# Half-row score products, a router folded into two earlier products, and a first normalization applied after an fp32 projection

### What is the reference?

```python
h = _L0_tok_ref(x, ...)                      # patch embedding, 64 images x 196 patches x 192
h = jnp.concatenate([broadcast(cls_tok), h], axis=1)
h = h + _L0_attn_ref(_layernorm(h, axis=-1), W_qkv, b_qkv, W_out, b_out)
h = h + _L0_ffn_ref(_layernorm(h, axis=-1), switch_w, switch_b, w1, b1, w2, b2)
# attention: qkv = x @ W_qkv + b_qkv; q, k rotated by cos and sin;
#            ctx = softmax(q k^T / 4) v per head; out = ctx @ W_out + b_out
# router:    probs = softmax(x @ switch_w + switch_b); expert = argmax; capacity 1.25 N / E, kept by largest prob
# expert:    gelu(x @ w1[e] + b1[e]) @ w2[e] + b2[e], times the largest prob
```

### What does the change do?

Five things are altered in the steps over images. (1) A score product now covers the 64 rows of one head (`r = slice(64 * i, 64 * i + 64)`) in place of 128 rows with zeros in one half. `kms` loses that half, one piece covers two heads and all queries or keys, both banks of a pair are filled in one piece, and `exps` and `largest` read both banks in one instruction of twice the size, six times a step in place of twelve. (2) The embedded rows are turned as fp32 without the norm's factor and multiplied in fp32 by `wq32` (`normed`, two fp32 products in place of five fp16 ones). GpSimd writes the standard deviation beside the row, where it meets the bias, and the factor `rstd1` is applied in `rotate` and in the copies of `values`. (3) The router's weights are folded: `wsw` joins the product for the values, and `wout @ wsw`, made once at the start, joins `context_out`, so that `turned` and `logits` and their copies are gone; `near` and `lga` carry and add the two parts. (4) Copies move: VectorE now takes all of `keys` (ScalarE took half), ScalarE takes `queries2`. (5) The lists of all engines are put in a new order.

```diff
...
-                        pool.tensor_tensor(rstd1[:, :], mve[:, 0, :], mhalf[:, :], ALU.pow).then_inc(S["ln1_rstd"], 1)
+                        wait(pool, S["near"], a - 1)
+                        carried(pool)
+                        pool.tensor_tensor(rstd1[:, p, :], mve[:, 0, :], mhalf[:, :], ALU.pow).then_inc(S["ln1_rstd"], 1)
+                        pool.wait_ge(S["ln1_rstd"], a + 1)
+                        wait(pool, S["t1_ps"], a - 1)
+                        carried(pool)
+                        pool.tensor_tensor(hx[:, p, :, D], mve[:, 0, :], rstd1[:, p, :], ALU.mult).then_inc(S["ln1_std"], 1)
...
-                def scaled_high():
-                    if on_a:
-                        act.wait_ge(S["ln1_rstd"], a + 1)
-                        act.wait_ge(S["ho"], 2 * (a + 1))
-                        wait(act, S["t1_ps"], a)
-                        for t in range(2):
-                            act.activation(s1[:, t, 0, 0:D], hx[:, p, t, :], ACT.Copy, scale=rstd1[:, t:t + 1]).then_inc(S["s1_hi"], 1)
-                        act.wait_ge(S["s1_hi"], 3 * a + 2)
-                        act.activation(s1[:, :, 1, D:256], s1[:, :, 0, P:D], ACT.Copy).then_inc(S["s1_hi"], 1)
-
                 def arrived():
                     if on_a:
                         act.wait_ge(S["t1_ps"], a + 1)
                         wait(act, S["v_ps"], a - 1)
-                        act.activation(t1[:, p, :, 0:TOK], half6[:, :, 0:TOK], ACT.Copy).then_inc(S["t1_cp"], 1)
+                        act.activation(t1[:, p, :, 0:TOK], full6[:, :, 0:TOK], ACT.Copy).then_inc(S["t1_cp"], 1)
...
                 def exps(u):
                     if on_c:
-                        g, kt = u // 2, u % 2
-                        act.wait_ge(S["st_ps"], 12 * c + u + 1)
-                        wait(act, S["ctx_ps"], 3 * (c - 1) + g // 2 + 1)
-                        act.activation(pt[:, kt, 2 * g:2 * g + 2, :].rearrange("p c n -> p (c n)"), ps[:, 2 + u % 2, 0:2 * TOK],
-                                       ACT.Exp, scale=HD ** -0.5).then_inc(S["exp"], 1)
+                        act.wait_ge(S["st_ps"], 6 * c + u + 1)
+                        wait(act, S["ctx_ps"], 3 * (c - 1) + u // 2 + 1)
+                        act.activation(pt[:, :, 2 * u:2 * u + 2, :].rearrange("p k c n -> p c k n"),
+                                       ps[:, 2:4, 0:2 * TOK].rearrange("p c (k n) -> p c k n", k=2), ACT.Exp, scale=HD ** -0.5).then_inc(S["exp"], 1)
...
-                def keys(u):
-                    if on_m:
-                        act.wait_ge(S["k_ps"], 2 * m + u + 1)
-                        wait(act, S["st_ps"], 12 * (m - 1))
-                        act.activation(kms[0:64, p, 3 * u:3 * u + 3, 0, 0:TOK], half6[0:64, 0:3, 0:TOK], ACT.Copy).then_inc(S["k_cpa"], 1)
+                def queries2(u):
+                    if on_c:
+                        act.wait_ge(S["q2_ps"], 2 * c + u + 1)
+                        wait(act, S["st_ps"], 6 * c)
+                        act.activation(q2t[:, 3 * u:3 * u + 3, 0:TOK], half7[:, 0:3, 0:TOK], ACT.Copy).then_inc(S["q2_cp"], 1)
 
                 def values():
                     if on_m:
                         act.wait_ge(S["v_ps"], m + 1)
                         wait(act, S["ctx_ps"], 3 * (m - 1))
-                        act.activation(va[:, p, :, :, 0:HD], ps[:, 4, 0:2 * D].rearrange("p (t h r) -> p t h r", t=2, r=HD),
-                                       ACT.Copy).then_inc(S["v_cp"], 1)
+                        both = ps[:, 4, 0:2 * (D + EXPERTS)].rearrange("p (t c) -> p t c", t=2)
+                        act.wait_ge(S["ln1_rstd"], m + 1)
+                        for t in range(2):
+                            act.activation(va[:, p, t, :, 0:HD], both[:, t, EXPERTS:].rearrange("p (h r) -> p h r", r=HD), ACT.Copy,
+                                           scale=rstd1[:, p, t:t + 1]).then_inc(S["v_cp"], 1)
+                        wait(act, S["lga"], m - 1)
+                        act.activation(near[:, p, :, :], both[:, :, 0:EXPERTS], ACT.Copy).then_inc(S["near"], 1)
...
+            pe.wait_ge(S["wot"], 2)
+            pe.wait_ge(S["wcent"], 4)
+            for i, n in enumerate((P, 65)):
+                o = ps[0:n, 2, 256 + i * EXPERTS:256 + (i + 1) * EXPERTS]
+                pe.matmul(o, wot[:, 0, i * P:i * P + n], wq32[:, 0, W_SW:W_V], start=True, stop=False)
+                pe.matmul(o, wot[0:64, 1, i * P:i * P + n], wq32[0:64, 1, W_SW:W_V], start=False, stop=True).then_inc(S["wo_sw"], 1)
...
-            def stacked(o, q, t, c, n):
-
-                for i, (a, w) in enumerate(((0, 0), (0, 1), (1, 0), (2, 2), (3, 3))):
-                    last = pe.matmul(o, t1[:, q, a, t * P:(t + 1) * P], wst[:, w, c:c + n], start=(i == 0), stop=(i == 4))
-                return last
+            def normed(o, q, t, c, n):
+
+                pe.matmul(o, t1[:, q, 0, t * P:(t + 1) * P], wq32[:, 0, c:c + n], start=True, stop=False)
+                return pe.matmul(o, t1[0:65, q, 1, t * P:(t + 1) * P], wq32[0:65, 1, c:c + n], start=False, stop=True)
...
                 def scores_t(u):
                     if on_c:
-                        g, kt = u // 2, u % 2
-                        pe.wait_ge(S["q2_cp"], 2 * c + (1 if g < 3 else 2))
-                        wait(pe, S["exp"], 12 * c + u - 1)
-                        for i in range(2):
-                            last = pe.matmul(ps[:, 2 + u % 2, i * TOK:(i + 1) * TOK], kms[:, 1 - p, g, i, kt * P:(kt + 1) * P],
-                                             q2t[:, g, 0:TOK], start=True, stop=True)
+                        pe.wait_ge(S["q2_cp"], 2 * c + (1 if u < 3 else 2))
+                        wait(pe, S["exp"], 6 * c + u)
+                        for kt in range(2):
+                            for i in range(2):
+                                r = slice(64 * i, 64 * i + 64)
+                                last = pe.matmul(ps[:, 2 + i, kt * TOK:(kt + 1) * TOK], kms[r, 1 - p, u, kt * P:(kt + 1) * P], q2t[r, u, 0:TOK],
+                                                 start=True, stop=True)
                         last.then_inc(S["st_ps"], 1)
...
-                        q, g = u // 6, u % 6
                         pe.wait_ge(S["q_cp"], 2 * m + (1 if u < 3 else 2))
-                        wait(pe, S["s_max"], 12 * m + u - 1)
-                        pe.matmul(ps[:, u % 2, 0:2 * TOK], qt[:, g, q * P:(q + 1) * P], kms[:, p, g, :, 0:TOK], start=True, stop=True).then_inc(S["s_ps"], 1)
+                        wait(pe, S["s_max"], 6 * m + u)
+                        for q in range(2):
+                            for i in range(2):
+                                r = slice(64 * i, 64 * i + 64)
+                                last = pe.matmul(ps[:, i, q * TOK:(q + 1) * TOK], qt[r, u, q * P:(q + 1) * P], kms[r, p, u, 0:TOK], start=True, stop=True)
+                        last.then_inc(S["s_ps"], 1)
...
                 def arrive():
                     if on_a:
-                        pe.wait_ge(S["s1_lo"], 2 * (a + 1))
-                        pe.wait_ge(S["s1_hi"], 3 * (a + 1))
+                        pe.wait_ge(S["ho"], 2 * (a + 1))
+                        pe.wait_ge(S["ln1_std"], a + 1)
                         wait(pe, S["q_cp"], 2 * (a - 1))
-                        for t, n in enumerate((P, REST2)):
-                            for c, src in enumerate((s1[0:n, t, 0, 0:P], s1[0:n, t, 1, 0:P], s1[0:n, t, 1, P:256], s1[0:n, t, 0, P:256])):
-                                last = pe.transpose(half6[:, c, t * P:t * P + n], src, idh[0:n, 0:n])
-                        last.then_inc(S["t1_ps"], 1)
-
-
-                def turned():
+                        turn_full(hx[:, p, :, :], full6).then_inc(S["t1_ps"], 1)
+
+
+                def prefix():
...
                 keys(0)
                 scores_t(0)
+                keys(1)
+                project(0)
+                queries(0)
+                scores_t(1)
                 queries2(1)
-                scores_t(1)
-                project(0)
+                queries(1)
+                maxima(0)
                 scores_t(2)
-                keys(1)
+                weighted(0)
+                maxima(1)
                 scores_t(3)
-                turned()
+                project(1)
                 scores_t(4)
-                scores_t(5)
-                weighted(0)
-                queries(0)
-                scores_t(6)
-                project(1)
-                queries(1)
-                scores_t(7)
-                maxima(0)
-                maxima(1)
-                scores_t(8)
+                maxima(2)
                 arrive()
-                scores_t(9)
-                maxima(2)
                 weighted(1)
                 maxima(3)
-                scores_t(10)
-                scores_t(11)
+                scores_t(5)
+                embed(0)
                 maxima(4)
-                embed(0)
+                weighted(2)
+                embed(1)
```

(161 more changed lines are left out.)

159 lines of the change are left out of this document (59 added, 100 removed).

### What does the profiler show before the change?

How to read it: one execution, slowest core, us unless ns; L and a number is a source line. 1 busy time by engine, 2 the same in 40 slices (tenths; PEclk the granted TensorE clock), 3 DMA queues, 4 the chain that set the end, 5 groups by cost and what they waited for, 6 DMA issues and landing times.

```text
span 2032.6 us, 67165 instructions
## 1 busy us (share of the span) xinstructions
PE 1788.2 (88%) x19494; PEld 1462.2 (72%) x19495; DVE 1610.4 (79%) x4636; ACT 1284.5 (63%) x2724; POOL 1332.5 (66%) x2244
## 2 busy tenths in 40 slices
PE   2479999999999999999999999998711399999998
PEld 2458787878787777778787878776411299988997
DVE  4578999999999999999999999997338666665664
ACT  0157777676767676777777676765222277766765
POOL 4356767676767677676767676763258467776775
PEclk9779999999999999999999999998555599999999
DMA  6022222231222222222222121210044111111110
GB/s 139 22 55 55 66 50 70 48 72 48 69 50 65 55 61 59 57 63 54 65 50 69 48 72 48 69 35 25 10 136 126 48 49 55 56 51 50 52 54 25
DMA packets 129558, 119.51 MB, mean 59 GB/s; under 512 B 11180, under 2 KB 123087, under 8 KB 129365
## 3 DMA queue, kind: packets, MB, share of 16 engines
q1 hardware_dynamic: 117102, 97.36, 20.2%
q0 software_dynamic: 12384, 21.21, 3.0%
HBM read 87.40 MB, written 35.59 MB: 61 GB/s over the span
## 4 chain that ended last, share of the span: by engine, by line
PE 83%; issue 6%; DVE 5%; DMA 2%; POOL 1%; ACT 1%; SPq 1%; POOLq 0%; DVEq 0%; ACTq 0%
PE ps L626 13%; PE ps L1401 9%; PE ps L1417 8%; PE ps L602 8%; PE ps L668 7%; PE ps L734 7%; PE ps L653 7%; PE ps L609 6%; PE ps L693 2%; PE ps L694 2%; PE ps L678 2%; PE ps L775 2%; PE ps L755 2%; PE ps L774 1%; DMA gb<-in_gr_dram 1%
## 5 line engine op out<-in xcount | busy, mean ns | idle before, releaser
L971 DVE TENSOR_REDUCE mx<-ps 128x2 f32<-128x394 f32 x768 | 410.4, 554 | 28.2 <-PE ps L734 27.9
L484 ACT ACTIVATE pt<-ps 128x394 f32<-128x394 f32 x768 | 356.1, 494 | 75.0 <-PE ps L653 69.0
L626 PE MATMUL ps<-wfs,xs 121*128 121x193 f16 x3072 | 307.3, 251 | 14.1 <-DVE xs L925 12.2
L385 POOL TENSOR_TENSOR qks<-qk,qks 128x192 f16<-128x192 f32 x256 | 154.3, 623 | 225.8 <-ACT qks L510 225.8
L626 PEld LDWEIGHTS ps<-wfs,xs 121*128 121x128 f16 x3072 | 271.9, 99 | 25.5 <-issue 14.6
L653 PE MATMUL ps<-q2t,kms 128*128 128x197 f16 x1536 | 247.5, 249 | 9.0 <-ACT pt L484 2.2
L734 PE MATMUL ps<-kms,qt 128*128 128x394 f16 x768 | 237.8, 337 | 4.9 <-DVE mx L971 4.8
L1526 DVE TENSOR_TENSOR hl<-hf,hh 128x512 f16<-128x512 f32 x171 | 119.0, 696 | 154.3 <-ACT hh L1323 154.3
L1401 PE MATMUL ps<-xt,w1s 128*128 128x256 f16 x1710 | 200.6, 276 | 1.8 <-issue 1.8
L602 PE MATMUL ps<-wst,t 128*128 128x384 f16 (+1 forms) x1280 | 190.9, 288 | 5.0 <-DVE rb L977 4.9
L1294 POOL DMA_INDIRECT out_dram<-orow,xr x114 | 146.7, 1287 | 65.1 <-issue 51.6
(11 more groups left out here) (245 smaller groups left out, 4554.5 us busy)
## 6 DMA issues: line engine op xcount, KB each, us to landing
xb<-in_xt_dram SPq DMA_DIRECT2D x64, 741.1 KB
xr<-records SPq DMA_DIRECT2D x57, 196.0 KB, 2.5
hp<-hx SPq DMA_DIRECT2D x64, 96.0 KB
hr<-hp SPq DMA_DIRECT2D x64, 96.0 KB
f<-in_L_ffn_w_dram SPq DMA_DIRECT2D x8, 576.0 KB
wr<-in_wr_dram SPq DMA_DIRECT2D x1, 3630.0 KB
hp<-hx SPq DMA_DIRECT2D x64, 51.0 KB
hr<-hp SPq DMA_DIRECT2D x64, 51.0 KB
```

Of the source, the lines that this page charges most:

```text
L385: pool.tensor_tensor(qks[:, 1 - p, t, HEADS * w:HEADS * (w + 1), 1 + w, :], src[:, w, :, :], hi[:, w, :, :], ALU.subtract).then_inc(S["qk_ ...
L484: act.activation(pt[:, kt, 2 * g:2 * g + 2, :].rearrange("p c n -> p (c n)"), ps[:, 2 + u % 2, 0:2 * TOK], ACT.Exp, scale=HD ** -0.5).then ...
L626: last = pe.matmul(ps[:, 6, t * 256:t * 256 + D + 1], xs[:, a, k, t * P:(t + 1) * P], wfs[:, w, k, :], start=(k == 0 and j == 0), stop=(k ...
L971: dve.tensor_reduce(mx[:, q, 2 * g:2 * g + 2], ps[:, u % 2, 0:2 * TOK].rearrange("p (b n) -> p b n", b=2), AX.X, ALU.max).then_inc(S["s_ma ...
```

### How long did it take before?

| | |
|---|---|
| time, median of 3 runs | 2028.04 us (2026.45 to 2033.26) |
| profiled execution, its own time | 2034.42 us |
| span of its profile | 2032.6 us |
| TensorE matmul busy, whole span | 1788.2 us (88%) |
| VectorE busy | 1610.4 us (79%) |
| ScalarE busy | 1284.5 us (63%) |
| GpSimd busy | 1332.5 us (66%) |
| mean granted TensorE clock | 0.935 of full |

### Did it help?

Run time went up by 5.5%.

The changed kernel takes 2143.82 us (2131.89 to 2149.14) where the kernel before took 2030.65 us on the same chip: a ratio of 1.0548, interval 1.0496 to 1.06. It is 5% slower; faster was forecast. The whole loss lies in the steps over images: from the first `squares` product to the last they take 1405.5 us where they took 1294.5, while the experts, whose code is the same, take 394 us in place of 401 (first to last product of `w1s`). A step, measured from one `squares` product to the next between 320 and 1120 us, takes 22.79 us on the mean, where it took 20.60.

A forecast was written before the change was run, and what follows sets the result against it. TensorE was taken to bound the image steps: cheaper scores brought it to 18.9 us, 0.5 of new waits to 19.4, 1.2 less over 67 steps, 80 us; predicted 1947 us, 1890 to 2000 in 8 of 10 cases.

The forecast's parts named there:

- TensorE bounds the steps: Steps over images: TensorE sets their time, busy 494 of 500 us at full clock, VectorE 460, ScalarE 367.
- The prices of the products: TensorE, per step: router's products 1.17 us and transposes about 0.35 go; projection rises from 2.6 to 4.1; score products cost 4.3.
- halves side by side: Score products on TensorE: two using different array halves and banks run together, taking off 1.4 to 2.0 us a step.
- the first failed step: TensorE, per step: 0.5 us of new waits, as scores wait for both banks and ScalarE's square separates the first two exponentials.
- the forecast gain of 1.2 us a step: Steps over images: 19.4 us each, 1.2 less than before, over 67 steps 80 us.
- The second failed step: GpSimd's list in its new order: the prediction gave it no term.
- VectorE was to fall by 2.2 us a step: VectorE, per step: two copies, the image's low halves and six fixed costs of maxima go, 18.9 us to about 17.
- The strongest way to the other side: Steps: halves do not overlap, TensorE's sum is nil, one-deep handover costs 0.4 us a step: 2055 us; chance of slower 0.11.

### Why the change made the kernel slower, and the prediction wrong

The main cause of the measured outcome is one moved line in GpSimd's list, not the new products. The change put GpSimd's share of the pixel subtraction at the head of its step, where it meets VectorE's share. Both read two tensors from SBUF, and VectorE's took 3.09 us in place of about 0.96 in every second step. With that piece put back behind `rstd_2`, and nothing else altered, the changed kernel took 2024.87 us in place of 2143.82, 0.5% less than the kernel before. With the like move made alone in the kernel before, that kernel took 2128.2 us, 4.5% more.

The Trainium skill, on its page "SBUF — State Buffer", section "Who interferes with whom", says that a VectorE instruction with two SBUF inputs contends with a GpSimd instruction that reads SBUF. The traces agree: 3.09 us beside 0.96. The section also says: "Issue order, not op shape, decides who blocks." Here the profile has VectorE's instruction begin 0.55 us ahead of GpSimd's and yet finish 0.84 us behind it; the starts on GpSimd are rough, so no run settles that.

How 2 us of one engine in every second step became 5% of the whole:

- The stretched subtraction stands ahead of the copy of the queries in VectorE's list. TensorE waited 1.77 us for that copy in every second step, 0.88 us a step on the mean.
- Behind 23 of 27 such waits the granted clock was 0.50 (1.2 GHz) for 3 to 10 us. The collision costs 2.08 us a step (22.79 less 20.71 with the piece put back), so 1.2 us are left beside the 0.88, and they are the clock: with the same wait a step took 22.4 us at full clock and 26.7 with some 10 us at 1.2 GHz. It was tested too: with eight useless products in the wait the clock stayed at 1.00 and the time fell to 2102.28 us, though 1.3 us of work had been added to each step.
- In the kernel before, which meets the collision in every step once the piece is moved, the clock stayed at 0.99 (waits of 0.87 and 0.36 us). The loss of 1.66 us a step is put down to VectorE, which lost 1.45 us in each step and was busy 460 of 500 us to begin with; this is argued, not tested.

Point by point, what the prediction said:

- That TensorE bounds the steps was right of the kernel before (busy 494 of 500 us), and wrong as a base for the sum after it. With the collision taken away and the projection done in fp16 with its low parts left out, some 3 us less work a step, the step stayed at 20.77 us, and at 20.5 to 20.6 where the clock was full throughout. The chain of work that ended last says the same. Its shares of the whole span, before and with the collision removed:

```profile
PE 83%; issue 6%; DVE 5%; DMA 2%; POOL 1%; ACT 1%; SPq 1%; POOLq 0%; DVEq 0%; ACTq 0%
PE 64%; DVE 15%; issue 10%; POOL 4%; DMA 2%; ACT 2%; DVEq 1%; SPq 0%; ACTq 0%; POOLq 0%
```

  TensorE's share is down by 19 points, and VectorE, GpSimd and "issue" (an engine waits for nothing that the profile shows) have taken them. In the front part of a step the chain runs from the turned rows over ScalarE, GpSimd's `xst` (0.7 us) and VectorE's list to the copy of the keys.
- The prices of the products were about right. This table counts TensorE's time in a step from the start of one piece to the next, waits included, in us:

| pieces | before | changed, collision removed |
|---|---|---|
| both score products | 5.05 | 3.56 |
| projection to queries, keys, values | 2.66 | 4.28 |
| router's own products | 1.17 | 0 |
| transposes of rows (`arrive`, `turned`, context) | 1.05 | 0.81 |
| pairs, embedding, weighted, squares, the rest | 10.67 | 12.06 |
| step | 20.60 | 20.71 |

  The score products lost 1.5 us, where 1.4 to 2.0 were expected from halves side by side, and 1576 columns in 0.45 us show that they are. The projection gained 1.6 where 1.5 was expected; its price before, 2.6, was called that of 20 units of 192 columns and is that of 30. The four lines add up to 1.3 us less, where 1.7 was forecast.
- The last line holds the first failed step: "I give 0.5 us of new waits". It was all that the sum had for this line, which grew by 1.4 us, and that takes the forecast gain of 1.2 us a step to nothing. Not all of the 1.4 is waiting: the idle time that the profile shows for TensorE rose by 0.5 us a step, from 0.22 to 0.70 (0.3 to 0.4 us ahead of the transposes of the second keys, 0.2 ahead of the second maxima), part of it in the score line. The sum had nothing for the change between full-row and half-row products. With the collision removed, twelve embedding products are followed after 1.12 us by a half-row piece and after 1.02 by a full-row one:

```profile
1010.71 1.18 PE L620 MATMUL ps<-wfs,xs 121*128 121x193 f16 x12
1011.83 0.34 PE L728 MATMUL ps<-kms,qt 64*128 64x197 f16 x4
...
1012.91 1.18 PE L620 MATMUL ps<-wfs,xs 121*128 121x193 f16 x12
1013.93 0.49 PE L673 MATMUL ps<-cst,ctxt 128*128 128x128 f32 x3
```

  Behind transposes and projections the difference is 0.09 to 0.10 us as well, and on the way back it is the same. A step has twelve such changes that it had not before, some 1.1 us; five of them, some 0.5 us, fall into the last line (six into the score line, one into the projection's). Another 0.5 us there are delays ahead of the second maxima and ahead of `context_out`. The rest is spread over the transposes and small pieces. This split is read from the trace of one kernel; no experiment moved these pieces.
- The second failed step was not a number but an omission: the prediction read the new order of the lists for TensorE and ScalarE and did not ask what GpSimd's list, in its new order, would run beside. It put that at nothing, and it cost 2.08 us a step: it turned no gain into a loss of 5%.
- VectorE was to fall by 2.2 us a step to about 17. With the collision removed it fell by 1.3, to 17.7 (busy 854 of 1000 us).
- The strongest way to the other side that it named, halves that do not overlap, did not come about. The loss came by another way.

Which link of the chain in the front part of the step sets the time was not tested. What order would let the cheaper score products pay was not tried.

### What carries over to other kernels?

When a change reorders an engine's list, set the new neighbours in time of VectorE and GpSimd side by side before anything else: two instructions that each read two SBUF tensors can run one after the other though they are on different engines. A wait of under 2 us on TensorE can cost more in clock than in idle time, so price a stall by the steps that follow it too. And a saving on the busiest engine is only worth what the chain through the other engines leaves of it: here 1.3 us less in the altered products came back as 1.4 us of waits, changeovers between kinds of product and small delays.

### What did the runs show of the hardware that was not expected?

- A TensorE wait of 1.66 to 1.77 us was followed by 3 to 10 us at 1.2 GHz in 23 of 27 cases and by none in four; with the wait cut to 0.45 us by useless products the clock stayed at 2.4 GHz. Shorter waits did not always leave it there. Waits of 0.87 and 0.36 us with 0.6 us of work between them did, but for four stretches of some 3 us in 1000. With the projection in fp16, waits of 0.8, 0.2 and 0.3 us within 3 us were followed by 1.2 GHz in 28 of 38 steps.
- VectorE's subtraction with two SBUF inputs took 0.94 to 0.97 us alone. Beside GpSimd's it took 3.09 us where the profile has VectorE begin 0.55 us earlier, and 2.27 to 2.49 where GpSimd began 0.05 to 0.27 us earlier. Both times it ended 0.84 us behind GpSimd's.
- A half-row piece is followed sooner by another half-row piece (0.18 us for four products of 197 columns) than by full-row products (0.27 us), and the order of the four makes no difference. Full-row products ahead of a half-row piece take 0.09 to 0.10 us more too.
- VectorE's reduce over 788 columns of two PSUM banks took 977 ns, where 394 columns of one took 554: six of them are 0.8 us cheaper a step than twelve.
